# Residual of the first half written by VectorE copies over an opening matmul

### What is the reference?

```python
def _L0_ffn_ref(x, ln_w, gate_w, up_w, down_w):
    var = jnp.mean(jnp.square(x), axis=-1, keepdims=True)
    nx = x * jax.lax.rsqrt(var + RMS_EPS) * ln_w
    g = jnp.einsum('bsh,ih->bsi', nx, gate_w)
    u = jnp.einsum('bsh,ih->bsi', nx, up_w)
    return jnp.einsum('bsi,hi->bsh', jax.nn.silu(g) * u, down_w)

x = _layernorm(x + _L0_attn_ref(x, ...), axis=-1)
x = _layernorm(x + _L0_ffn_ref(x, ...), axis=-1)
x = _layernorm(x + _L1_attn_ref(x, ...), axis=-1)
x = _layernorm(x + _L1_ffn_ref(x, ...), axis=-1)
```

### What does the change do?

The identity products of the first half are gone. In their place TensorE makes one small opening matmul for each bank of `ps_y`, with `start=True`, from operands that lie ready (`n2[0]`, the high parts), after the wait for the low parts. VectorE then waits for these, copies the four tiles over what they wrote, and signals `y_start`, for which TensorE waits ahead of the down products of the first chunk. The copies stand on VectorE behind the low parts of the second chunk's weights. The second half keeps its order.

```diff
-def first_residual(nc, out, ident, tiles):
-
-    for t, x in enumerate(tiles):
-        nc.tensor.matmul(out[:, t, :], ident[:], x, start=True, stop=False, skip_group_check=True)
...
-        y_start = sem("y_start")
+        y_open, y_start = sem("y_open"), sem("y_start")
...
             def residual(half):
+                if half == 0:
+                    dve.wait_ge(y_open, 1)
                 for t in range(T):
                     last = nc.vector.tensor_copy(ps_y[:, t, :], tile(half, t))
                 last.then_inc(y_start, 1)
...
                 gate_up_low(first + 1, 1)
                 if half == 1:
                     norm(0)
-                    residual(1)
+                residual(half)
                 work(first, 0)
...
+            def open_sums():
+
+                for t in range(T):
+                    last = nc.tensor.matmul(ps_y[:, t, :], n2[0][:, 0, 0:P], n2[0][:, 0, :], start=True, stop=False,
+                                            skip_group_check=True)
+                last.then_inc(y_open, 1)
+
             x_transposed(0)
-            first_residual(nc, ps_y, sh.ident, [tile(0, t) for t in range(T)])
             for half in range(2):
                 first = NI * half
                 pe.wait_ge(nt_lo, KC * (half + 1))
+                if half == 0:
+                    open_sums()
                 gate_up(first, 0)
                 gate_up(first + 1, 1)
-                if half == 1:
-                    pe.wait_ge(y_start, 1)
+                pe.wait_ge(y_start, half + 1)
                 down(first, 0)
```

### What does the profiler show before the change?

One profiled execution on the slowest core, in us unless ns is written; L12 is line 12 of the kernel. 1 busy time (PEld: TensorE's weight loads), 2 busy tenths in 40 slices (PEclk: granted clock), 3 DMA queues, 4 the chain that ended last, 5 costly groups with the idle time before them and its releaser, 6 DMA issues. The chain is left out here.

```text
span 942.4 us, 13852 instructions
## 1 busy us (share of the span) xinstructions
PE 858.0 (91%) x4840; PEld 708.3 (75%) x4840; DVE 625.8 (66%) x976; ACT 446.6 (47%) x1196; POOL 277.1 (29%) x213
## 2 busy tenths in 40 slices
PE   5688989896799999899987799999999999999986
PEld 4566767674588888688867688888888888888865
DVE  6878888885574447544455656666666666666795
ACT  3698989895233333333434433333333333343433
POOL 1344535454030000000035223333333333333332
PEclk9899999998899999999998899999999999999998
DMA  8000000000033332333201020302020202010002
GB/s 283 24 23 2 24 1 0 0 2 1 23 103 97 100 100 85 118 133 101 99 23 68 1 112 1 112 1 112 0 111 0 111 0 111 0 45 1 11 1 90
DMA packets 17558, 52.51 MB, mean 56 GB/s; under 512 B 3568, under 2 KB 3568, under 8 KB 15600
## 3 DMA queue, kind: packets, MB, share of 16 engines
q1 hardware_dynamic: 17520, 52.02, 15.8%
HBM read 49.91 MB, written 2.10 MB: 55 GB/s over the span
## 5 line engine op out<-in xcount | busy, mean ns | idle before, releaser
L375 POOL TENSOR_TENSOR a_p<-a_p,a_rinv 128x1024 f32<-128x1024 f32 x64 | 94.6, 1499 | 124.1 <-DVE a_rinv L544 124.1
L415 ACT ACTIVATE a_p<-a_sc,a_nmax 128x256 f32<-128x256 f32 (+1 forms) x256 | 112.9, 449 | 15.2 <-DVE a_nmax L538 14.0
L972 DVE SCALAR_TENSOR_TENSOR f_gated<-f_th,f_ps_g 128x512 f32<-128x512 f32 x28 | 19.2, 687 | 98.2 <-ACT f_th L898 98.2
L1234 POOL TENSOR_TENSOR a_wpl<-a_p_raw,a_wph 128x512 fp32r<-128x512 f32 x32 | 41.2, 1318 | 128.3 <-ACT a_wph L1323 128.3
L220 PE MATMUL a_ps_y<-a_wpl,a_oth 128*128 128x512 f32 x188 | 75.0, 399 | 0.0
L219 PE MATMUL a_ps_y<-a_wph,a_oth 128*128 128x512 f32 x188 | 74.1, 394 | 0.6 <-issue 0.6
L898 ACT ACTIVATE f_th<-f_ps_g 128x512 f32<-128x512 f32 x28 | 16.7, 597 | 120.3 <-PE f_ps_u L221 120.3
L221 PE MATMUL a_ps_y<-a_wph,a_otl 128*128 128x512 f32 x188 | 73.7, 392 | 0.0
L1279 ACT ACTIVATE a_oth<-a_ps_t 128x512 fp32r<-128x512 f32 x46 | 27.5, 598 | 70.8 <-PE a_ps_t L1600 70.8
L701 PE MATMUL a_ps_t<-ident,a_p 128*128 128x128 f32 x384 | 56.6, 285 | 3.6 <-ACT a_pt_k L440 3.6
L1382 DVE TENSOR_REDUCE a_sc<-xr 128x12 f32<-128x1536 f32 (+2 forms) x48 | 58.2, 1213 | 0.6
(11 more groups left out here) (360 smaller groups left out, 2711.1 us busy)
## 6 DMA issues: line engine op xcount, KB each, us to landing
gu_raw<-ffn SPq DMA_DIRECT2D x28, 512.0 KB, 4.1
a_q_raw<-wqkv SPq DMA_DIRECT2D x7, 1536.0 KB, 7.2
a_p_raw<-wproj SPq DMA_DIRECT2D x8, 1024.0 KB, 4.8
d_raw<-ffn SPq DMA_DIRECT2D x28, 256.0 KB, 2.6
a_xs<-hidden SPq DMA_DIRECT2D x4, 512.0 KB, 3.4
x<-hidden SPq DMA_DIRECT2D x1, 2048.0 KB, 13.9
a_q_raw<-wqkv SPq DMA_DIRECT2D x4, 384.0 KB, 3.4
out<-a_q_raw SPq DMA_DIRECT2D x6, 256.0 KB, 2.0
```

What stands on the lines that cost most here:

```text
L375: nc.gpsimd.tensor_tensor(p[:, c % 2, :, :], p[:, c % 2, :, :], spread(rinv[:, c % 2, t, :], 2, p.shape[-1]), ALU.mult).then_inc(done, 1)
L415: last = nc.scalar.activation(p[:, c % 2, j, :], s[:, c % 2, j, :], ACT.Exp, bias=nmax[:, c % 2, j:j + 1], accum_out=rsum[:, c % 2, t, j:j ...
L1234: nc.gpsimd.tensor_tensor(wp2[1][:, j, :], p_raw[:, j, :], wp2[0][:, j, :].bitcast(F32), ALU.subtract).then_inc(wp_lo, 1)
```

### How fast was the old version?

| | before |
|---|---|
| median of 3 runs | 943.68 us |
| profiled execution, its own time | 944.13 us |
| its span | 942.4 us |
| TensorE busy (matmul) | 858.0 us, 91% |
| TensorE weight loads | 708.3 us, 75% |
| VectorE busy | 625.8 us, 66% |
| ScalarE busy | 446.6 us, 47% |
| GpSimd busy | 277.1 us, 29% |
| mean granted clock of TensorE | 0.976 |
| first half's residual on TensorE | 246.75 to 251.03 us of the span |

### What was predicted before the run?

TensorE was taken to set the pace from the first gate product on, after normalization feeds it. An earlier start gave -0.2 us, up to -0.6, against a possible late clock rise; expected 943.6 us, range 942.6 to 945.4 us.

### Did it help?

Change in run time: +0.24%.

| | before | after |
|---|---|---|
| median, 20 runs each | 942.97 us | 945.46 us |
| lowest to highest | 940.46 to 945.58 us | 941.57 to 948.07 us |
| profiled execution, its own time | 944.13 us | 945.64 us |
| its span | 942.4 us | 943.9 us |
| TensorE busy (matmul) | 858.0 us | 857.5 us |

The changed kernel is slower: the ratio of the times is 1.0024, with a 95% interval of 1.0013 to 1.0035, or 1.2 to 3.3 us of 943 us. The work moved as planned: VectorE is busy 2.5 us longer.

A forecast was written before the change was run, and what follows sets the result against it.

The forecast's parts named there:

- The sum for a clock that rises in time: Before the gate products: waiting until 249.28 us, then four opening matmuls of 0.93 us together; -0.2 us, up to -0.6.
- The copies: Four copies on VectorE, 2.7 us in its idle time, ending near 253.1 us, 8 us before the down products; no cost.
- The late clock: TensorE's clock rises late after standing still from about 247.0 to 249.3 us, slowing the following matmuls; about even odds.
- full case: Late clock rise: opening matmuls cost 0.93 us more, gate products at half clock 1.5 us more; about +2 us, 945.7 us.
- mild form: A late rise of TensorE's clock after the pause that costs only +0.7 us, expected for most late rises.
- The spread: Whole-kernel times of the runs before, 942.44 to 943.69 us; the change was likeliest too small to tell from it.

### Why was the prediction wrong?

**Main cause.** The change made the kernel slower (945.46 against 942.97 us, ratio 1.0024) because it took work off TensorE in a place where that work kept the engine going while its clock was still low. TensorE now stands still for 2.4 us between the transposes and the opening matmuls; in one of the two profiles of the changed kernel its clock then rose 11.5 us after the first transpose instead of 4.8 us, and 1.97 us were lost by the first down product; in the other it rose in time. With five useless matmuls in the idle stretch, and all else of the change in place, the loss was gone (ratio to before 0.9998, interval 0.9987 to 1.0010), and in its profile the stretch from the first transpose to the first down product fell from 20.26 to 18.01 us. With the four opening matmuls moved into the idle stretch instead, the loss was gone too (ratio 0.9991, interval 0.9980 to 1.0001, where the changed kernel on the same chip had 1.0027, interval 1.0009 to 1.0045). The runs carry this and not the single profiles, since one profile of the changed kernel can show either outcome.

- **The sum for a clock that rises in time held.** The prediction said that the path would end at the last low part plus four opening matmuls, 0.2 to 0.6 us earlier than before. In the second profile of the changed kernel, where the clock rose in time, the stretch from the first transpose to the first down product was 17.75 us against 18.29 us: 0.54 us shorter.
- **The copies cost nothing, as predicted.** They were put at 2.7 us in VectorE's idle time, ending 8 us ahead of their use. They took 2.47 us and ended 9.6 us ahead of it in the first profile, and with the copies and their wait alone added to the kernel before, the time was the same (ratio 1.0001, interval 0.9988 to 1.0014).
- **The late clock was named, and its price for a full case was right:** about +2 us, of which 1.5 us for some 3 us of gate products at half clock. The first profile of the changed kernel showed +1.97 us, the opening matmuls at 2.07 us, and 3.5 us of gate products at half clock.
- **The step that failed is the weight of the late clock:** the prediction gave it "about even odds, mostly in a mild form of +0.7 us". No profile showed a mild form. Of the three profiles of kernels with the idle stretch (two of the changed kernel, one with the first half's residual left out), two had a late rise, at 11.5 and 11.9 us after the first transpose, both with more than 3 us of gate products at half clock; the third rose at 4.4 us. In the four without the stretch, or with part of it filled, the clock rose 4.2 to 4.8 us after the first transpose. The loss over all runs, 1.2 to 3.3 us, is nearer to the full case than to half of a mild one. The prediction put the likeliest time at 943.6 us and its upper end at 945.4 us, below its own 945.7 us for the full case; the median came to 945.46 us.
- **The spread was taken from three runs.** They lay 1.25 us apart, and the change was expected to vanish in that. Twenty runs of the kernel before lie 5.1 us apart, and it is their number, not a small spread, that makes a loss of 2.3 us visible.
- **What could have warned of it:** in the profile of the kernel before the clock rises near 248.1 us, after TensorE had worked 4.8 us without a break, the last 1.4 us of it on identity products. The change put the break there, so an idle stretch in its place deserved the full price with more than a small chance. It was a warning and no proof: in the second profile of the changed kernel the clock rose without that work. How often it rises late, only runs could tell.

The Trainium skill, "TensorE: Matmul & The Clock Gate", Part 1, says that "the default state is throttled, and activity releases the throttle", and warns that the number of slow matmuls differs between runs of one kernel. Both agree with these profiles: 0.50 after the engine's pause in each, and in two profiles of the same changed kernel eight gate products at half clock in one and none in the other.

What stays open: why the same idle stretch delays the rise in one execution and not in another, how often it does, and whether the rise can be later than the two seen. Each profile shows one execution, and these show a difference of 2.5 us between the branches with the early one 0.54 us below before; the mean loss of 2.3 us is more than a late rise in every run would give at 1.97 us each, while the interval's lower end of 1.2 us would need one in about 7 runs of 10 ((1.2 + 0.54) / 2.5). The two profiles show no loss elsewhere: outside the stretch they take 923.6 and 924.5 us, and that of the kernel before 924.1 us. The longest runs of the changed kernel (948.07 and 948.38 us, mean granted clock 0.971 and 0.967) may hold a later rise or slow stretches elsewhere; they weren't profiled.

### What carries over to other kernels?

Work on TensorE that hides behind another engine's path is not free to remove if the clock is still low there: look at the granted clock around it, and if it rises in or just behind that work, allow for the case that the products behind the idle stretch run at half clock. Here the useful remedy was to put needed work into the wait rather than behind it: the same four opening matmuls, issued before the wait for the low parts, took the time from the first transpose to the first down product to 17.05 us, from 20.26 us in one profile of the changed kernel and 17.75 us in the other. Where the clock decides, take several profiles and many runs; one profile of the changed kernel showed a gain of 0.54 us and another a loss of 1.97 us.

### What did the runs show of the hardware?

- The clock can rise while TensorE stands still. In the second profile of the changed kernel it went to full speed near 247.9 us, although the last transpose had ended at 247.2 us; 2.4 us of standing still did not take it down again.
- A gap of 0.9 us (five useless matmuls in the idle stretch) or 1.2 us (the four opening matmuls moved there) did no harm in the one profile of each: the clock was at 1.00 before the gap ended, and stayed there.
- One kernel's time goes with its granted clock: in 29 runs of the kernel before on one chip the shortest took 940.77 us with a mean granted clock of 0.981 and the longest 945.70 us with 0.974.
- VectorE's copies of 128 x 512 fp32 into PSUM took 2.47 to 2.48 us for four beside running gate products, and the products kept to about 0.23 us each in the kernels whose clock was up: no contention between them was seen.
